# Q and K projections of the next head pair put between the attention slices of the current one

### What does this kernel compute?

```python
# layer 0
q = split_heads(x @ Wq); k = split_heads(x @ Wk); v = split_heads(x @ Wv)
qc = q - q.mean(-1); kc = k - k.mean(-1)
scores = qc @ kc^T / 64 + var(q)[:, None] * var(k)[None, :] / 64   # ddof=1
out = (softmax(scores) @ v) @ Wo
# layer 1
q, k = heads(x @ W_attn); v = heads(x)
y = softmax(causal(q @ k^T / 8)) @ v
e = v[1:] - y[:-1]
qa = -leaky_relu(-q[1:] / 8, 0.02); ka = sigmoid(0.02 * (x[:-1] @ W_k2) / 8)
y2 = tril(qa @ ka^T) @ e
out = y @ W_proj + y2 @ W_proj
```

### What was edited?

Projections go through a new `proj2` that takes two strips of 512 positions at a time into `PS6` and `PS7`. The work that prepares a head pair becomes a list of chunks. Those of pair c+1 for Q and K (weight loads, centring, projections) are issued during pair c, at most two after each slice; V and the sums of squares (layer 0), the Wk2 projection and the V staging (layer 1) are issued after pair c is done. The product with V has one bank per head (`PS4`, `PS5`) in place of two in turn. The copies of odd heads and of the staged q and k are issued on the GpSimd queue in place of the SyncE queue.

```diff
+        def proj2(wslot, sl2s, rhs=None):
+            src = rhs or XN
+            out = []
+            for j, sl2 in enumerate(sl2s):
+                out.append((PS6 if j == 0 else PS7, sl2))
+            for c2 in range(C):
+                for j, sl2 in enumerate(sl2s):
+                    psb = PS6 if j == 0 else PS7
+                    b.op("t", "matmul", psb.t[:, 0:512], wap(wslot, c2),
+                         src.t[:, c2 * T + sl2 * 512: c2 * T + sl2 * 512 + 512],
+                         start=(c2 == 0), stop=(c2 == C - 1),
+                         r=wres(wslot) + src.rr(c2 * T + sl2 * 512,
+                                                c2 * T + sl2 * 512 + 512),
+                         w=psb.res)
+            return out
+
+        def sl2_pairs():
+            return [tuple(range(p, min(p + 2, SL2))) for p in range(0, SL2, 2)]
...
         def l0_attn():
-            for c in range(C):
+            def prep_chunks(c):
+                ch = []
...
+                def load_prep_q(c=c, wq_s=wq_s):
+                    wslot_load(wq_s, "Wq", c)
...
+                ch.append(load_prep_q)
...
+                def load_prep_k(c=c, wk_s=wk_s):
+                    wslot_load(wk_s, "Wk", c)
...
+                    wslot_load(wv_s, "Wv", c)
+                ch.append(load_prep_k)
+
+                def mk_proj(wsl, dst_ch, pair):
+                    def go(wsl=wsl, dst_ch=dst_ch, pair=pair):
+                        for psb, sl2 in proj2(wsl, pair):
+                            b.op("v", "tensor_copy",
+                                 CH.t[:, dst_ch * T + sl2 * 512:
+                                      dst_ch * T + sl2 * 512 + 512],
+                                 psb.t[:, 0:512], r=psb.res,
+                                 w=CH.res[dst_ch:dst_ch + 1])
+                    return go
+
+                for pair in sl2_pairs():
+                    ch.append(mk_proj(wq_s, qch, pair))
+                for pair in sl2_pairs():
+                    ch.append(mk_proj(wk_s, kch, pair))
...
+                vch = [mk_projv(pair) for pair in sl2_pairs()]
...
+                vch.append(mk_sqvar(qch, QST, ONESA, "q"))
+                vch.append(mk_sqvar(kch, KST, ONESB, "k"))
+                return ch, vch
+
+            def attn_pair(c, inject):
+                qch = c & 1
                 for sl in range(NSL):
...
-                        yps = (PS4, PS5, PS6, PS7)[hs + 2 * (sl % 2)]
+                        yps = PS4 if hs == 0 else PS5
...
-                            b.op("q", "dma_start", stream=f"od{oslot}",
+                            b.op("g", "dma_start", stream=f"od{oslot}",
...
+                    for _ in range(2):
+                        if inject:
+                            inject.pop(0)()
+
+            ch, vch = prep_chunks(0)
+            for f in ch + vch:
+                f()
+            pend = []
+            for c in range(C):
+                if c + 1 < C:
+                    nxt, vnxt = prep_chunks(c + 1)
+                    pend = nxt
+                else:
+                    vnxt = []
+                attn_pair(c, pend)
+                for f in pend:
+                    f()
+                for f in vnxt:
+                    f()
+                pend = []
...
         def l1_attn():
...
+                ch.append(lambda c=c, wq_s=wq_s: wslot_load(wq_s, "Wattn", c))
+                ch.append(lambda c=c, wk_s=wk_s: wslot_load(wk_s, "Wattn", C + c))
+                ch.append(lambda c=c, wk2_s=wk2_s: wslot_load(wk2_s, "Wk2", c))
...
+                for pair in sl2_pairs():
+                    ch.append(mk_proj(wq_s, qch, pair, None))
+                for pair in sl2_pairs():
+                    ch.append(mk_proj(wk_s, kch, pair, 0.125))
...
+                for pair in sl2_pairs():
+                    after.append(mk_projk2(pair))
...
+                after.append(vstage)
+                return ch, after
...
-                        yps = (PS4, PS5, PS6, PS7)[hs + 2 * (sl % 2)]
+                        yps = PS4 if hs == 0 else PS5
...
-                    pyA = (PS4, PS6)[sl % 2]
-                    pyB = (PS5, PS7)[sl % 2]
+                    pyA, pyB = PS4, PS5
...
+                attn_pair(c, nxt)
+                wterm_pair(c, nxt)
+                for f in nxt:
+                    f()
+                for f in anxt:
+                    f()
```

More of the change, by code:

```diff
@@ L358, in l0_attn @@
             vstv = VST.t[:, :].rearrange("p (t h e) -> p t h e", t=TT, h=2)
-            for c in range(C):
+            nh = 2 * C
+            def prep_chunks(c):
                 wq_s, wk_s, wv_s = (c & 1), 2 + (c & 1), 4 + (c & 1)
                 qch, kch, sqch = (c & 1), 2 + (c & 1), 4
[L362 to L415, removed]
@@ new lines, in prep_chunks @@
+                ch = []
+                def load_prep_q(c=c, wq_s=wq_s):
+                    wslot_load(wq_s, "Wq", c)
+                    w3 = wslice(wq_s).rearrange("p (h e) -> p h e", e=64)
+                    b.op("v", "tensor_reduce", SCR.t[:, 0:nh], w3, AX, ALU.add,
+                         r=wres(wq_s), w=SCR.res)
+                    b.op("v", "tensor_scalar_mul", SCR.t[:, 0:nh], SCR.t[:, 0:nh],
+                         1.0 / 64.0, r=SCR.res, w=SCR.res)
+                    for hh in range(nh):
+                        b.op("v", "tensor_scalar_sub",
+                             wslice(wq_s)[:, hh * 64:(hh + 1) * 64],
+                             wslice(wq_s)[:, hh * 64:(hh + 1) * 64],
+                             SCR.t[:, hh: hh + 1],
+                             r=wres(wq_s) + SCR.res, w=wres(wq_s))
@@ new lines, in prep_chunks @@
+                ch.append(load_prep_q)
+                def load_prep_k(c=c, wk_s=wk_s):
+                    wslot_load(wk_s, "Wk", c)
+                    k3 = wslice(wk_s).rearrange("p (h e) -> p h e", e=64)
+                    b.op("v", "tensor_reduce", SCR.t[:, 0:nh], k3, AX, ALU.add,
+                         r=wres(wk_s), w=SCR.res)
+                    b.op("v", "tensor_scalar_mul", SCR.t[:, 0:nh], SCR.t[:, 0:nh],
+                         1.0 / (64.0 * 64.0), r=SCR.res, w=SCR.res)
+                    b.op("v", "tensor_scalar_mul", wslice(wk_s), wslice(wk_s),
+                         1.0 / 64.0, r=wres(wk_s), w=wres(wk_s))
+                    for hh in range(nh):
+                        b.op("v", "tensor_scalar_sub",
+                             wslice(wk_s)[:, hh * 64:(hh + 1) * 64],
+                             wslice(wk_s)[:, hh * 64:(hh + 1) * 64],
+                             SCR.t[:, hh: hh + 1],
+                             r=wres(wk_s) + SCR.res, w=wres(wk_s))
+                    wslot_load(wv_s, "Wv", c)
@@ new lines, in prep_chunks, with mk_projv, go @@
+                for pair in sl2_pairs():
+                    ch.append(mk_proj(wq_s, qch, pair))
+                for pair in sl2_pairs():
+                    ch.append(mk_proj(wk_s, kch, pair))
+                def mk_projv(pair):
+                    def go(pair=pair, wv_s=wv_s):
+                        segs = proj2(wv_s, pair)
+                        nt = 4 * len(segs)
+                        for j, (psb, sl2) in enumerate(segs):
+                            b.op("v", "tensor_copy",
+                                 TBF.t[:, j * 512:(j + 1) * 512], psb.t[:, 0:512],
+                                 r=psb.res, w=TBF.res[j:j + 1])
+                        for j, (psb, sl2) in enumerate(segs):
+                            transpose_strip(TBF.t[:, j * 512:(j + 1) * 512],
+                                            TBF.res[j:j + 1], 4 * j,
+                                            start=(j == 0), stop=(j == len(segs) - 1))
+                        t0 = segs[0][1] * 4
@@ L420, in l0_attn @@
                              r=PT.res, w=VST.res[0:1])
[L421 to L442, removed]
@@ new lines, in mk_projv, with mk_sqvar, go @@
+                    return go
+                vch = [mk_projv(pair) for pair in sl2_pairs()]
+                def mk_sqvar(ch_src, stage, onesb_, sname):
+                    def go(ch_src=ch_src, stage=stage, onesb_=onesb_, sname=sname,
+                           sqch=sqch):
+                        b.op("s", "activation", CH.t[:, sqch * T: sqch * T + T],
+                             CH.t[:, ch_src * T: ch_src * T + T], ACT.Square,
+                             r=CH.res[ch_src:ch_src + 1], w=CH.res[sqch:sqch + 1])
+                        for hs in range(2):
+                            for g in range(SL2):
+                                b.op("t", "matmul", PS6.t[0:1, 0:512],
+                                     onesb_.t[hs * 64:(hs + 1) * 64, 0:1],
+                                     CH.t[hs * 64:(hs + 1) * 64,
+                                          sqch * T + g * 512: sqch * T + g * 512 + 512],
+                                     start=True, stop=True,
+                                     r=CH.res[sqch:sqch + 1] + onesb_.res, w=PS6.res)
```

(74 more changed lines are left out.)

### What did one profiled run look like?

How to read it: one execution, slowest core, us unless ns; L and a number is a source line. 1 busy time by engine, 2 the same in 40 slices (tenths; PEclk the granted TensorE clock), 3 DMA queues, 4 the chain that set the end, 5 groups by cost and what they waited for, 6 DMA issues and landing times.

```text
span 8989.1 us, 88379 instructions; the slowest of 8 cores (8888.7 to 8989.1 us)
## 1 busy us (share of the span) xinstructions
PE 5328.2 (59%) x27392; PEld 2897.3 (32%) x27392; DVE 3838.5 (43%) x6209; ACT 1788.5 (20%) x1851; POOL 202.3 (2%) x260
## 2 busy tenths in 40 slices
PE   4766677488355555555436766665773555555544
PEld 2443344233133333322214433343331333333321
DVE  3333333522544444446443333334225444455564
ACT  1333334000021122110003333331001221111100
POOL 0000000000000000000010000000000000000000
PEclk8666666777666666667657767667895666666666
DMA  3222211111111111110032222111121111111111
GB/s 37 17 16 17 20 14 14 12 12 13 14 10 11 10 11 11 8 8 10 7 72 17 17 16 19 16 14 14 12 22 8 11 11 10 10 10 8 8 10 45
DMA packets 277067, 140.08 MB, mean 16 GB/s; under 512 B 215042, under 2 KB 264322, under 8 KB 276610
## 3 DMA queue, kind: packets, MB, share of 16 engines
q1 hardware_dynamic: 67714, 58.92, 10.1%
q0 software_dynamic: 208896, 75.51, 7.1%
HBM read 117.59 MB, written 16.78 MB: 15 GB/s over the span
## 4 chain that ended last, share of the span: by engine, by line
PE 46%; DVE 26%; DMA 12%; issue 9%; ACT 6%; DVEq 1%; POOL 0%; ACTq 0%; SPq 0%; POOLq 0%
PE ps L114 17%; PE psb L114 15%; PE psa L114 14%; DMA TF<-TF 11%; DVE TF L114 6%; ACT BCb L114 5%; DVE STT L114 4%; DVE BCb L114 4%; DVE CH L114 2%; DVE TBF L114 2%; DVE QST L114 2%; DVE WP L114 1%; DVE X L114 1%; DVE KST L114 1%; DVE XN L114 1%
## 5 line engine op out<-in xcount | busy, mean ns | idle before, releaser
L114 PE MATMUL ps<-BCb,VST 128*65 128x256 bf16 x6400 | 1267.9, 381 | 529.2 <-DVE BCb L114 506.4
L114 PEld LDWEIGHTS ps<-BCb,VST 128*65 128x65 bf16 x6400 | 1001.8, 160 | 797.8 <-issue 626.8
L114 PE MATMUL psa<-XN,WP 128*128 128x512 bf16 (+1 forms) x2816 | 948.5, 422 | 454.0 <-DVE WP L114 364.0
L114 ACT ACTIVATE BCb<-psa 128x1024 bf16<-128x1024 f32 (+1 forms) x832 | 824.4, 991 | 1727.2 <-PE psb L114 1482.0
L114 DVE RECIPROCAL TF<-ps 1x256 f32<-1x256 f32 x512 | 896.8, 1752 | 398.4 <-PE ps L114 390.0
L114 PE MATMUL psb<-XN,WP 128*128 128x512 bf16 x2816 | 939.2, 418 | 51.1 <-DVE CH L114 47.0
L114 ACT ACTIVATE BCb<-psb 128x1024 bf16<-128x1024 f32 (+1 forms) x832 | 821.0, 987 | 100.6 <-PE psb L114 92.2
L114 PE MATMUL psa<-CH 64*128 64x256 bf16 x2304 | 528.3, 367 | 443.2 <-DVE BCb L114 180.3
L114 PE MATMUL ps<-IDENTB,BA 128*128 128x128 bf16 x1024 | 129.5, 307 | 863.4 <-DVE BA L114 863.4
L114 ACT ACT_TABLE_LOAD x43 | 55.2, 1283 | 2892.3 <-PE psa L114 1826.4
L114 PE MATMUL psb<-CH 64*128 64x256 bf16 x2304 | 542.0, 374 | 121.9 <-DVE BCb L114 57.7
(11 more groups left out here) (101 smaller groups left out, 4580.8 us busy)
## 6 DMA issues: line engine op xcount, KB each, us to landing
TF<-TF SPq DMA_DIRECT2D x512, 64.0 KB, 3.8
out<-X POOLq DMA_DIRECT2D x32, 512.0 KB, 3.0
X<-x POOLq DMA_DIRECT2D x32, 256.0 KB, 13.8
WP<-Wk POOLq DMA_DIRECT2D x32, 256.0 KB, 4.5
QST<-CH SPq DMA_DIRECT2D x32, 256.0 KB, 2.9
KST<-CH SPq DMA_DIRECT2D x32, 256.0 KB, 2.9
WP<-Wattn POOLq DMA_DIRECT2D x32, 256.0 KB, 4.4
WP<-Wq POOLq DMA_DIRECT2D x16, 256.0 KB, 4.7
```

What stands on the lines that cost most here:

```text
L114: instr = getattr(obj, rec["f"])(*rec["a"], **rec["k"])
```

### How fast was the old version?

| | |
|---|---|
| time, median of 2 runs | 8961.28 us (8934.28 to 8988.27) |
| profiled execution | 8990.74 us, span 8989.1 us on the slowest core |
| PE (TensorE matmul) busy | 5328.2 us, 59% |
| DVE (VectorE) busy | 3838.5 us, 43% |
| ACT (ScalarE) busy | 1788.5 us, 20% |
| chain that ended last | PE 46%, DVE 26%, DMA 12% (of it the broadcast TF<-TF 11%) |
| granted TensorE clock, mean of the slowest core | 0.678 of full speed |

### What happened to the run time?

The kernel now needs 4.5% more time.

The change makes the kernel slower: 9392.46 us (median of 11 runs, 9329.49 to 9483.42) against 9000.51 us of the kernel before, run beside it (median of 10). The ratio, taken from the fast executions of both kernels alone, is 1.0452, 95% interval 1.0402 to 1.0503. The prediction had the direction and 9200 us; the time lies outside its range, which ended at 9340.

A forecast was written before the change was run, and what follows sets the result against it. VectorE's chain, about 12.4 of 13.7 us per layer 0 slice, was taken as the bound. Slices add 46 to 52 us, boundaries save 30; 14 net losses of 16 to 22 make 220 to 310, layer 1 even: 9200 us, range 8960 to 9340.

The forecast's parts named there:

- the saving between two pairs: Layer 0's attention, between head pairs: moving Q and K projections with their preparation out saves 30 of 82 us per boundary.
- the mechanism of the loss: Layer 0, slices 0 to 2: in-order VectorE delays slice 1's reciprocal about 17 us; second chunks wait for PSUM copies.
- 46 to 52 us: Layer 0, slices 0 to 2: time added per boundary by TensorE's stalls and four chunks of 4 to 7 us.
- stalls about 23 us in slice 1 and 4 in slice 2: TensorE's waits in layer 0 for weight preparation and for PSUM banks whose copies stand behind both products.
- 220 to 310 us: Layer 0's total loss: 16 to 22 us at each of 14 boundaries.
- called even: Layer 1's attention: about 17 us saved per boundary, offset by slice 2's chunk pair, about 12 us, and 3 us of copies.
- The way to a faster kernel that was named: Both layers: shorter stalls, layer 1's waits absorb projections; 12 us gained at 28 boundaries, 8630 us; over 2% faster: chance 0.11.
- the load wait: Layer 0, after slice 0's products: VectorE waits about 5 us for weights whose loading begins only there.

### Why was the prediction right in direction and too small in size?

**The main cause.** The kernel became slower because the moved work stands in the wrong places of VectorE's order in the first slices of layer 0's attention. With two projection chunks between the same two slices, the second waits for the copies of the first, and these stand in VectorE's list behind both products of the slice before (its multiplications by the broadcast reciprocals); TensorE idled 15.7 and 7.1 us for them. With one chunk per slice, and all else as changed, the kernel took 9003.05 us instead of 9392.46 (1.0075 times the kernel before instead of 1.0452). The second part is the preparation of the weights, put between slice 0's products and slice 1's reciprocal; the third, that its loads began there, behind copies moved to the same queue. With the copies back on their old queue the kernel took 9150.51 us (1.0265), with the preparation also moved ahead of slice 0 8979.98 us (0.9999). With all three undone and the projections still between the slices it took 8733.50 us, 2.5% less than before (interval 1.8 to 3.3%).

**Right: the saving between two pairs.** It was put at 30 us, from the rows that gave the place 82 us; from the last slice's first reciprocal to that of the next pair the trace shows 94.07 us before and 63.54 after, 30.5 saved.

**Right: the mechanism of the loss.** It was forecast that slice 1's reciprocal would start about 17 us after its matmuls ended (20.1 measured, from 632.76 to 652.82), and that second chunks (a chunk projects Q or K over 1024 positions) would stall for copies behind the products.

**Wrong: the size of the stalls.** The step that failed is the sum "46 to 52 us" lost in slices 0 to 2, with "stalls about 23 us in slice 1 and 4 in slice 2". TensorE's waits were 12.68 and 15.73 us in slice 1 and 7.10 in slice 2, 35.5 in place of 27; the four chunks took 4.9, 6.7, 3.6 and 6.6 us, about the 4 to 7 of the forecast. The sum is 57.3 us, and 57.1 by the distances between the reciprocals. The 8.5 us of stalls at 14 boundaries are 119 us. 2.7 of the 8.5 are the load: VectorE waited 7.70 us for Wq and not 5, since the load is issued 2.4 us after the copy ahead of it on GpSimd (633.42 against 631.00), a delay that the time from issue to landing doesn't hold. Where the other 5.8 went short stays open, since the prediction gives the 23 and the 4 without their terms. The point of 9200 also lay near the lower end of the sum's own 220 to 310 us; layer 0's boundaries alone cost 373. The kernel before took 9000.51 us beside the change and not the 8961.28 that the forecast started from, which is 39 of the 192 us between 9200 and 9392.46; without it the time would still lie outside the range (1.0452 times 8961.28 is 9366).

**Nearly right: layer 1.** It was called even. From the last matmul of layer 0's output projection to that of layer 1's, core 0 took 2433.9 us before and 2443.9 after (8578.8 - 6144.9 and 8998.6 - 6554.7; the feed-forward block in it is the same in both): 10 us lost per sequence. TensorE's timeline of the changed kernel there:

```profile
3016.80 5.37 PE L114 MATMUL ps<-XN,WP 128*128 128x512 bf16 x16 [7.48 <-DMA WP<-Wattn]
...
3039.95 0.59 PE L114 MATMUL ps<-XN,WP 128*128 128x512 bf16 x1 [9.36 <-DVE CH L114]
```

The same two waits stand here, 7.48 us for a late load and 9.36 us for copies. In the kernel with one chunk per slice, whose layer 1 is that of the changed kernel, the stretch took 2444.0 us, and in the one with the copies back on SyncE and layer 0's preparation early 2420.4 (granted clocks 0.692 and 0.691): the move of the copies, which makes the loads late, costs 23.6 us per sequence there, and without it layer 1 is a little faster than before. The way to a faster kernel that was named, 12 us gained at each boundary of both layers, was closed in the changed kernel by the stalls it was set against. With the three parts undone, layer 0 gained 14.4 us at each boundary (188.01 to 173.63 us per pair), and layer 1 far less, some 10 us per sequence (2423.9).

**Overlooked: what the queue held.** The prediction counted the load wait but not that it is the move of the copies that makes it. In the kernel before, GpSimd's queue held nothing but weight loads during the attention, and Wq for a later pair went out as soon as its slot was free (at 684.19, right after the projection that read the slot had ended). With the copies back on SyncE the kernel took 9150.51 us, and the waits for Wq were gone. Before each sequence's output projection of layer 0, a wait of 17.6 us (35.3 in 2) for Wo arose in the same way and was not foreseen.

The Trainium skill, "PSUM — Partial Sum Buffer", section "Engine vs sequencer instructions", says that the queues of ScalarE, VectorE and GpSimd are strictly first in, first out. The trace of the changed kernel agrees for VectorE and GpSimd: copies whose input TensorE had finished at 650.35 start at 665.27 behind the products, and the load of Wq is issued at 633.42 behind the copy at 631.00.

**Not tried by itself.** The single bank per head was not put back alone. The waits of the product with V for it (idle until `DVE BB`, all in layer 1) come to 88.7 us in 20 waits in the changed kernel and to 87.3 us in the one that is 2.5% faster than before; the kernel before has none. So it is not what made the difference between these two; what part of the 88.7 us it costs against the kernel before is open.

### What carries over to other kernels?

When work is moved into the gaps of one engine, write down the in-order list of the engine that feeds and empties it: here each chunk needed VectorE once before and once after, and there the list was nearly full (12.4 of 13.7 us per slice). Put at most one consumer of a buffer between two passes of that list, and put preparation where the list is idle (14.87 us before slice 0) and not where it is busiest. A queue that only prefetches is worth keeping for that alone: one copy with a late dependency ahead of the loads made those that were waited for 7.6 us late.

The Trainium skill, "DMA: Bandwidth & Descriptors", section "Rules for kernel authors", asks to issue a DMA early and to wait for it late. The run with the copies back on SyncE, where the loads again go out early, agrees: the waits for Wq and Wattn, 7.6 us each, vanished.

### What did the runs show of the hardware that was not expected?

A chunk of 16 matmuls took 3.6 us right behind a slice's matmuls and 6.6 us (697.04 to 703.63) after a wait of 7.10 us. The windows of these two chunks in the changed kernel (busy times and counts, then the granted clock, DMA share, GB/s):

```profile
686.30:690.00 3.70, 3.64 (x18) 1.48 (x16) 0.30 (x1) 0.00 (x0) 0.00 (x0) 1.00 0.42 18
697.00:703.40 6.40, 6.15 (x16) 2.15 (x17) 0.69 (x1) 0.00 (x0) 0.43 (x1) 0.55 0.02 5
```

The granted clock was 1.00 of full speed (2.4 GHz) in the first and 0.55, nearly all at 1.2 GHz, in the second. The chunk behind the wait of 12.68 us took 4.92 us at 0.73, the one behind 15.73 us 6.7 at 0.56. Beside its length, each of the three stalls went with 1.3 to 3.1 us more on the chunk behind it than the 3.6 us at full clock.

On GpSimd's queue the issues of three DMAs in a row began 2.4 us apart (631.00, 633.42, 635.84), with 0.55 to 0.92 us shown for each.
